# GpSimd drains in five turns of its tile loop where it drained in one

## The chip, the cores and the metric

The kernel runs on one core of a Trainium2 chip. The metric is the device time of one execution in microseconds (us). The profile comes from one execution; its times are counted from the first instruction of the program. TensorE is called PE, VectorE DVE, ScalarE ACT, GpSimd POOL and SyncE SP.

## The reference

A gated cross-attention block and a gated mixture of experts, in float32, on 8 batches of 256 rows of 256 columns:

```python
x = x + jnp.tanh(g_xattn[0]) * _L0_xattn_ref(_layernorm(x, axis=-1), ctx_1024, ctx_1024, Wq, Wk, Wv)
x = x + jnp.tanh(g_ffn[0]) * _L0_ffn_ref(_layernorm(x, axis=-1), Wg, W1, b1, A1, B1, W2, b2, A2, B2, W3, b3, A3, B3)
return x
```

The second line concerns us. Each of the 2048 rows is routed to two of eight experts by the two largest of eight scores. An expert is a gated network of width 512 with a low-rank addition to each of its three matrices:

```python
h1 = _lora_in(xf, W1, b1, A1, B1)
h3 = _lora_in(xf, W3, b3, A3, B3)
g = jax.nn.silu(h1) * h3
y_e = _lora_out(g, W2, b2, A2, B2)
y = jnp.einsum('te,ted->td', gates, y_e)
```

## The kernel before

The first third of the run (to about 117 us in the profile) computes the attention batch by batch and folds the low-rank factors into the experts' weights. Then comes the routing, and from there to the end a loop over 39 tiles (`NT_SLOTS`). A tile is up to 128 rows that go to one expert. The last few tiles of the list can be empty: their rows all point past the output, and are left out of the scatter.

The work of tile i is spread over the engines, each with its own instruction stream, with semaphores between them:

- POOL gathers the tile's rows from DRAM into one of four buffers `xg` (`gather`, an indirect DMA, L1056). Ahead of it a one-column copy puts the tile's row numbers into `colg` (L1034).
- PE transposes the gathered rows (`x_transposes`, L630), multiplies by the two upper matrices (`up`, L640), transposes the product of the two (L648) and multiplies by the lower matrix (`down`, L657).
- ACT and DVE split operands into high and low parts, add biases and apply the gate. ACT writes the scaled bias into one of two buffers `ys` (`scaled_bias`, L929). It first waits until the scatter of tile i - 2, which read the same buffer, has landed. DVE then adds the result of `down` into it (`result`, L1517).
- POOL copies the column of destination rows (L1067) and adds the 128 rows of `ys` into the output in DRAM (`scatter`, an indirect DMA with addition, L1079). Two tiles may add into the same output row, so scatter i waits until scatter i - 1 has landed (L1075). Landing here means that the DMA's semaphore is complete.
- SP loads the biases of coming tiles, 640 KB each, one for each tile (L440, L465). Each load waits for the landing of an earlier scatter. The last of them is issued at 235.8 us.

POOL's loop is written out turn by turn. Turn i first gathers tile i + 3 (`XBUF` is 4), in the first three turns also does two pieces of weight work, and then scatters tile i - 1. So gathers and scatters are issued alternately by one engine, in this order, and whatever holds up POOL holds up both. PE meets the same order from the other side: in its tile i it transposes the rows of tile i + 1.

POOL also drains once in its loop: `pool.drain()` (L1101) is a POOL instruction that waits for no semaphore; the instructions behind it start when it ends. In the kernel before it stands at the end of turn 35 (`NT_SLOTS - XBUF`), behind the scatter of tile 34. From turn 36 on there is nothing left to gather. A further drain of each engine stands at the end of the program; the profile puts it on L91.

Of the kernel before, what the change touches and what calls it, by code (L numbers as in the profile page):

```python
# [42 lines left out]
NT_SLOTS = TOK * K // P + E - 1  # L43
XBUF = 4
# [36 lines left out]
def flamingo(nc, x, ctxT, wqkv, tables, mask, gates_in, w_all, lora, biases, wgT, ident_in, consts, out):  # L81
# [9 lines left out]
    with whole:  # L91
# [897 lines left out]
        def _(pool):  # L989
            def weight_lo(s, u, m):  # L990
                pool.wait_ge(s_wh, s * UNITS + m + 1)
                nc.gpsimd.tensor_tensor(w_dst(WL, s, m), stage[stage_of(s * UNITS + m)][:, :], w_dst(WH, s, m).bitcast(F32),  # L992
                                        ALU.subtract).then_inc(s_wl, 1)
# [44 lines left out]
            def gather(i):  # L1038

                q = i % XBUF  # L1040
                if i >= XBUF:
                    pool.wait_ge(s_xT, i - XBUF + 1)
                    pool.wait_ge(s_gs, i - XBUF + 1)
                if i == 0:
                    pool.wait_ge(s_col, 1)
                    pool.wait_ge(s_store, 32 * (B - 1))
                    pool.wait_ge(s_gates_d, 16)
                else:
                    if i == NA:
                        pool.wait_ge(s_eid, 2)  # L1050
                        pool.wait_ge(s_rows, 2)
                    one_column(colg, gidxA if i < NA else gidxB, i, v1 if i == 1 else place(i))
                if i == NA:
                    pool.wait_ge(s_store, 32 * B - 16)
                    pool.wait_ge(s_gates_d, 32)
                nc.gpsimd.indirect_dma_start(out=xg[q][:], out_offset=None, in_=xn2_d[0:JA * P, :] if i < NA else xn2_d,  # L1056
                                             in_offset=bass.IndirectOffsetOnAxis(ap=colg[:, i:i + 1], axis=0)
                                             ).then_inc(s_xg[q], 16)
# [3 lines left out]
            def scatter(i):  # L1062

                p = i % 2
                if i in (0, NA):
                    pool.wait_ge(s_routed, 1 if i < NA else 2)
                nc.gpsimd.tensor_copy(cols[:, i:i + 1], (sidxA if i < NA else sidxB)[:, bass.ds(place(i), 1)]).then_inc(s_col, 1)  # L1067
                column[0] += 1
                if i == NT_SLOTS - 1:
                    pool.wait_ge(s_ys, i + 1)  # L1070
                if i == 0:
                    pool.wait_ge(s_store, 32 * (B - 1))
                    pool.wait_ge(s_last, 16)
                else:
                    pool.wait_ge(s_scat[1 - p], 16 * ((i + p) // 2))  # L1075
                pool.wait_ge(s_col, column[0])  # L1076
                if i < NT_SLOTS - 1:
                    pool.wait_ge(s_ys, i + 1)  # L1078
                nc.gpsimd.indirect_dma_start(out=out_rows, out_offset=bass.IndirectOffsetOnAxis(ap=cols[:, i:i + 1], axis=0),  # L1079
                                             in_=ys[p][:], in_offset=None, bounds_check=last_row,  # L1080
                                             oob_is_err=False, compute_op=ALU.add).then_inc(s_scat[p], 16)
# [10 lines left out]
            for i in range(NT_SLOTS):  # L1092
                if i + XBUF - 1 < NT_SLOTS:
                    gather(i + XBUF - 1)
                if i < 3:
                    weight_lo(E - 1, 1, 2 * i)
                    weight_lo(E - 1, 1, 2 * i + 1)
                if i >= 1:
                    scatter(i - 1)
                if i == NT_SLOTS - XBUF:  # L1100
                    pool.drain()  # L1101
            scatter(NT_SLOTS - 1)

# [511 lines left out]
```

## Time and profile before

| what | value |
|---|---|
| median of 3 runs | 328.14 us (328.02 to 329.46) |
| the profiled execution's own time | 328.63 us |
| its span, from first to last instruction | 326.8 us |
| granted clock of TensorE, mean | 0.976 |
| PE busy | 300.9 us, 92% |
| DVE busy | 248.6 us, 76% |
| ACT busy | 207.0 us, 63% |
| POOL busy | 210.5 us, 64% |
| 39 gathers, median from issue to landing | 3.3 us |
| 39 scatters, median from issue to landing | 4.3 us |

The profiled execution took 0.49 us more than the median; 1.8 us of it lie outside the span. Busy shares are means over stages that differ: they do not say what a stage is bound by. For that one reads the idle time of an engine and what ended it. POOL's drains are instructions of its sequencer, and their time is not in its busy time.

### The profile page before, as it was taken

Reading aid. Unit: us, or ns where it says so; the run is one execution under the profiler, and the core shown is the slowest. Engines: PE = TensorE matmul, PEld = TensorE weight load, DVE = VectorE, ACT = ScalarE, POOL = GpSimd, SP = SyncE. Lnnn points to the kernel's source line nnn. Section 1 sums busy time; section 2 is a strip of 40 time slices with the busy share of each in tenths; the row PEclk is TensorE's granted clock in tenths of the full one; section 3 lists DMA queues with packets and bytes.
Section 4 is the critical chain, followed back from the end, with each engine's and each line's share of the span. In section 5 each row is a group of like instructions: output and inputs, shape, how many; then the busy total and the mean of one; then the engine's idle time right before and its main releaser. Section 6 shows DMA issues by size and latency. Waiting matters only on the chain. (4 is left out here: it accounts for less than half of the span.)

```text
span 326.8 us, 7436 instructions
## 1 busy us (share of the span) xinstructions
PE 300.9 (92%) x1755; PEld 231.7 (71%) x1755; DVE 248.6 (76%) x607; ACT 207.0 (63%) x486; POOL 210.5 (64%) x246
## 2 busy tenths in 40 slices
PE   8669989989999698999999999999999999999992
PEld 4548778777887555876777667677777777777761
DVE  2678879878899988787998877577777777786771
ACT  5625756656679648769657657475675575576562
POOL 2447878967986169776474756466567767676344
PEclk9979999997999969999999999999999999999998
DMA  7957998999884248676665667576553233433300
GB/s 254 391 153 217 283 256 275 279 264 261 262 235 131 67 143 274 203 213 196 154 192 149 189 157 211 132 204 203 138 135 52 49 56 59 67 48 47 50 0 0
DMA packets 30424, 54.35 MB, mean 166 GB/s; under 512 B 7232, under 2 KB 15808, under 8 KB 30112
## 3 DMA queue, kind: packets, MB, share of 16 engines
q1 hardware_dynamic: 14672, 36.10, 34.7%
q0 software_dynamic: 7488, 9.36, 16.8%
q10 hardware_dynamic: 8224, 8.42, 8.3%
q8 instruction: 17, 0.28, 0.4%
q14 instruction: 23, 0.19, 0.2%
HBM read 41.92 MB, written 10.65 MB: 161 GB/s over the span
## 5 line engine op out<-in xcount | busy, mean ns | idle before, releaser
L1079 POOL DMA_INDIRECT out<-ys,cols x39 | 63.5, 1629 | 54.7 <-DMA out<-ys,cols 42.2
L883 ACT ACTIVATE gh<-bank 128x512 fp32r<-128x512 f32 x39 | 23.4, 599 | 54.6 <-PE bank L648 54.4
L640 PE MATMUL bank<-WH,xh 128*128 x156 | 55.8, 439 | 0.0
L1056 POOL DMA_INDIRECT xg<-xn_rows,colg x39 | 41.2, 1056 | 20.5 <-POOL colg L1034 10.3
L992 POOL TENSOR_TENSOR WL<-stage,WH 128x512 bf16<-128x512 f32 x38 | 48.0, 1282 | 8.2 <-ACT WH L752 8.1
L640 PE MATMUL bank<-WH,xl 128*128 x156 | 49.0, 395 | 0.0
L640 PE MATMUL bank<-WL,xb 128*128 x156 | 47.2, 384 | 0.0
L752 ACT ACTIVATE WH<-stage 128x512 fp32r<-128x512 f32 x38 | 22.9, 628 | 18.2 <-DVE stage L1112 14.9
L640 PEld LDWEIGHTS bank<-WH,xl 128*128 128x128 f32 x156 | 29.2, 188 | 6.8 <-DVE xl L1495 0.4
L657 PE MATMUL bank<-WH,gh 128*128 x156 | 32.1, 327 | 1.4 <-ACT gh L883 1.4
L1499 DVE TENSOR_TENSOR gl<-bank,gh 128x512 fp32r<-128x512 f32 x39 | 26.9, 688 | 7.9 <-ACT gh L883 7.4
L1511 DVE TENSOR_TENSOR g<-g,h 128x512 f32<-128x512 f32 x39 | 27.1, 694 | 5.0 <-ACT h L945 0.6
L1505 DVE TENSOR_TENSOR h<-bank,BA 128x512 f32<-128x512 f32 x23 | 15.9, 692 | 17.9 <-PE bank L640 16.0
L657 PEld LDWEIGHTS bank<-WH,gh 128*128 128x128 f32 x156 | 24.0, 190 | 7.4 <-issue 2.1
L1517 DVE SCALAR_TENSOR_TENSOR ys<-bank,gsel,ys 128x256 f32<-128x256 f32 x39 | 18.9, 483 | 10.5 <-ACT ys L929 9.0
L657 PE MATMUL bank<-WH,gl 128*128 x156 | 25.0, 282 | 0.8 <-DVE gl L1499 0.8
L648 PEld LDWEIGHTS bank<-ident,g 128*128 128x128 f32 x156 | 19.2, 140 | 8.5 <-DVE g L1511 1.5
L640 PEld LDWEIGHTS bank<-WH,xh 128*128 128x128 f32 x156 | 24.0, 189 | 1.6 <-issue 0.4
L945 ACT ACTIVATE h<-h 128x512 f32<-128x512 f32 x39 | 24.9, 637 | 0.1
L1112 DVE TENSOR_TENSOR stage<-bank,stage 128x512 f32<-128x512 f32 x38 | 24.7, 677 | 0.3 <-DMA stage<-w_all_in 0.2
L887 ACT ACTIVATE gb<-gh 128x512 bf16<-128x512 f32 x39 | 24.9, 638 | 0.0
L640 PEld LDWEIGHTS bank<-WL,xb 128*128 128x128 bf16 x156 | 9.0, 98 | 21.3 <-issue 21.3
(229 smaller groups left out, 711.7 us busy)
## 6 DMA issues: line engine op xcount, KB each, us to landing
BB<-biases_in SPq DMA_DIRECT2D x16, 640.0 KB, 4.0
stage<-w_all_in SPq DMA_DIRECT2D x38, 256.0 KB, 4.5
BA<-biases_in SPq DMA_DIRECT2D x8, 640.0 KB, 4.0
WL<-w_all_in SPq DMA_DIRECT2D x10, 256.0 KB, 4.5
LS<-WH SPq DMA_DIRECT2D x45, 48.0 KB
xn_rows<-xn ACTq DMA_DIRECT2D x8, 256.0 KB, 4.7
out<-x ACTq DMA_DIRECT2D x7, 256.0 KB, 2.5
cx<-ctxT_in ACTq DMA_DIRECT2D x6, 256.0 KB, 6.1
```

The source lines that it names most:

```text
L640: last = nc.tensor.matmul(dst[:, :], lhs[p][:, c * P:(c + 1) * P], W[:, bass.ds(e * (UNITS * UC) + (2 * kind + c) * UC, HID)], start=(part ...
L657: last = nc.tensor.matmul(pY[:, 0:D], lhs[:, c * P:(c + 1) * P], W[:, bass.ds(e * (UNITS * UC) + 4 * UC + c * D, D)], start=(part == 0 and ...
L752: nc.scalar.activation(w_dst(WH, s, m), stage[stage_of(s * UNITS + m)][:, :], ACT.Copy).then_inc(s_wh, 1)
L883: nc.scalar.activation(gh[:], pG[:, :], ACT.Copy).then_inc(s_gh, 1)
L887: nc.scalar.activation(gb[:], gh[:].bitcast(F32), ACT.Copy).then_inc(s_gb, 1)
L945: nc.scalar.activation(h1[:], h1[:], ACT.Silu).then_inc(s_silu, 1)
L992: nc.gpsimd.tensor_tensor(w_dst(WL, s, m), stage[stage_of(s * UNITS + m)][:, :], w_dst(WH, s, m).bitcast(F32), ALU.subtract).then_inc(s_wl, 1)
L1056: nc.gpsimd.indirect_dma_start(out=xg[q][:], out_offset=None, in_=xn2_d[0:JA * P, :] if i < NA else xn2_d, in_offset=bass.IndirectOffsetOn ...
L1079: nc.gpsimd.indirect_dma_start(out=out_rows, out_offset=bass.IndirectOffsetOnAxis(ap=cols[:, i:i + 1], axis=0), in_=ys[p][:], in_offset=No ...
L1112: nc.vector.tensor_tensor(stage[b][:, :], pW[m % 2][:, :], stage[b][:, :], ALU.add).then_inc(s_add, 1)
L1499: nc.vector.tensor_tensor(gl[:], pG[:, :], gh[:].bitcast(F32), ALU.subtract).then_inc(s_gl, 1)
L1511: nc.vector.tensor_tensor(g[:], g[:], h1[:], ALU.mult).then_inc(s_g, 1)
```

## The change

In the loop over the turns of POOL, the drain at the end of turn 35 is replaced by a drain at the end of each turn whose number leaves 3 when divided by 8. These are turns 3, 11, 19, 27 and 35. So the drain behind the scatter of tile 34 stays, and four more stand behind the scatters of tiles 2, 10, 18 and 26. Nothing else differs.

```diff
                 if i >= 1:
                     scatter(i - 1)
-                if i == NT_SLOTS - XBUF:
+                if i % 8 == 3:
                     pool.drain()
             scatter(NT_SLOTS - 1)
```

## Rows read from the trace of the kernel before

**Rows 1.** Stretches: engines' busy us, PE's granted clock, DMA share, GB/s.

```profile
20.92:24.33 3.41, 3.41 (x12) 2.47 (x11) 2.87 (x11) 1.86 (x4) 1.42 (x2) 0.50 0.15 29
170.00:207.00 37.00, 36.14 (x223) 26.97 (x222) 28.38 (x70) 22.16 (x56) 20.62 (x29) 1.00 0.65 174
275.00:304.00 29.00, 29.00 (x181) 22.10 (x180) 21.29 (x36) 18.23 (x48) 19.81 (x24) 1.00 0.36 54
```

**Rows 2.** Waits, 136 to 245 us: engine, line, releaser: us, times, longest.

```profile
POOL out L1079 <- DMA out<-ys,cols: 30.8, 18, 3.5
```

**Rows 3.** POOL, turn 11 and next: start, us, instruction, idle before, releaser.

```profile
190.09 1.96 POOL L1079 DMA_INDIRECT out<-ys,cols  x1 [2.05 <-DMA out<-ys,cols]
...
192.53 1.01 POOL L1056 DMA_INDIRECT xg<-xn_rows,colg  x1 [0.27 <-POOL colg L1034]
193.55 0.19 POOL L1067 COPY cols<-sidxA 128x1 uint32 x1
195.04 1.60 POOL L1079 DMA_INDIRECT out<-ys,cols  x1 [1.30 <-DMA out<-ys,cols]
```

**Rows 4.** Landing after issue: scatters at 190.09, 304.77, 323.68; gather at 238.17.

```profile
DMA to landing us min/median/max: 4.7/4.7/4.7
...
DMA to landing us min/median/max: 3.9/3.9/3.9
...
DMA to landing us min/median/max: 2.7/2.7/2.7
...
DMA to landing us min/median/max: 3.8/3.8/3.8
```

**Rows 5.** POOL's timeline in turn 19 and the next: scatters, then a gather.

```profile
230.70 1.65 POOL L1079 DMA_INDIRECT out<-ys,cols  x1 [1.12 <-DMA out<-ys,cols]
...
236.09 1.60 POOL L1079 DMA_INDIRECT out<-ys,cols  x1 [2.07 <-DMA out<-ys,cols]
...
238.17 1.01 POOL L1056 DMA_INDIRECT xg<-xn_rows,colg  x1 [0.27 <-POOL colg L1034]
```

**Rows 6.** PE's timeline: the transposes of tiles 24 and 31.

```profile
241.99 0.33 PE L630 MATMUL bank<-ident,xg 128*128 128x128 f32 x1
...
275.89 0.38 PE L630 MATMUL bank<-ident,xg 128*128 128x128 f32 x2
```

**Rows 7.** Drains of POOL by line: operation, count, ns min/median/max, first and last start.

```profile
L1101 POOLq DRAIN  x1: 7947/7947/7947, 304.5 to 304.5; - x1
...
L91 POOLq DRAIN  x1: 3147/3147/3147, 323.5 to 323.5; - x1
```

**Rows 8.** The chain that ended last, its last piece: start, us, what.

```profile
323.46 1.79 POOLq L91
```

**Rows 9.** POOL's timeline from the scatter of tile 34 to that of 38.

```profile
304.77 1.60 POOL L1079 DMA_INDIRECT out<-ys,cols  x1 [1.23 <-DVE ys L1517]
313.22 0.18 POOL L1067 COPY cols<-cst 128x1 uint32 x1 [6.85 <-issue]
314.22 1.59 POOL L1079 DMA_INDIRECT out<-ys,cols  x1 [0.81 <-DVE ys L1517]
...
323.68 1.57 POOL L1079 DMA_INDIRECT out<-ys,cols  x1 [1.71 <-DMA out<-ys,cols]
```

**Rows 10.** POOL's timeline in turn 3 and the next: the two scatters.

```profile
147.48 1.61 POOL L1079 DMA_INDIRECT out<-ys,cols  x1 [1.16 <-DMA out<-ys,cols]
...
152.34 1.60 POOL L1079 DMA_INDIRECT out<-ys,cols  x1 [1.56 <-DMA out<-ys,cols]
```

**Rows 11.** POOL's timeline in turn 27 and the next: scatter, then gather of tile 31.

```profile
267.06 1.60 POOL L1079 DMA_INDIRECT out<-ys,cols  x1 [1.24 <-DMA out<-ys,cols]
...
269.14 1.39 POOL L1056 DMA_INDIRECT xg<-xn_rows,colg  x1 [0.27 <-POOL colg L1034]
```

**Rows 12.** DVE's timeline: the results of tiles 34 and 38.

```profile
303.44 0.48 DVE L1517 SCALAR_TENSOR_TENSOR ys<-bank,gsel,ys 128x256 f32<-128x256 f32 x1
...
321.30 0.48 DVE L1517 SCALAR_TENSOR_TENSOR ys<-bank,gsel,ys 128x256 f32<-128x256 f32 x1 [1.30 <-PE bank L657]
```

## Prediction

> **What bounds the kernel now.** I read the table of stretches first. From 275 to 304 us PE is busy all of the time [rows 1]: that part of the tile loop runs at PE's pace. From 170 to 207 us it is busy 36.14 of 37 us [rows 1], so something else takes a little. The list of waits names it: between 136 and 245 us POOL's scatters wait 18 times, 30.8 us in all, for the scatter before them to land [rows 2]. The timeline shows the rhythm of that stage: the scatter at 190.09 us lands 4.7 us later, and the next one starts at 195.04, 0.25 us after it landed [rows 3, 4]. Each scatter starts when the one before has landed, and POOL issues the next gather about 2 us behind a scatter. So a delay of one scatter is handed on to all gathers and scatters behind it.
>
> PE has no reserve against this chain. The gather of tile 24 starts at 238.17 us and lands 3.8 us later, at 241.97; PE starts on its rows at 241.99 [rows 4 to 6]. So what the chain of scatters loses before 238 us, PE loses too, and behind that tile PE works at its own pace with nothing to make the time up by. Later there is reserve: the gather of tile 31 starts at 269.14 us, 6.75 us ahead of its transposes [rows 6, 11].
>
> **What a drain costs.** The trace shows two drains on POOL with DMAs ahead of them. One starts at 304.5 and takes 7.95 us, so it ends at 312.45 [rows 7]; the other starts at 323.46 and takes 3.15, so it ends at 326.61 [rows 7, 8]. Each stands right behind a scatter, at 304.77 and 323.68 us, whose own records last 1.60 and 1.57 us [rows 9]. These scatters land 3.9 and 2.7 us after their start, at 308.67 and 326.38 [rows 4]. So the drains end 3.8 and 0.23 us after the landing. What differs is what POOL has issued: ahead of the first drain 39 gathers and 35 scatters, 74 indirect DMAs; between the two only 4. Then 3.8 / 74 = 0.051 us for each DMA, and 0.23 / 4 = 0.057, alike within the rounding of the rows. I take from this that a drain waits for the landing of the last DMA and then for 0.051 us for each DMA issued since the drain before. Two points do not prove it.
>
> Other readings set the ends. Counted from the end of the scatter's own record, 306.37 and 325.25 us, the drains last 6.08 and 1.36 us longer: a line through both has 0.067 us for each DMA and 1.09 us fixed, with no wait for landing. This is the low end.
>
> The Trainium skill (Perfetto Trace Analysis, DMA Instruction — SWDGE (GPSIMD)) says that such a record ends when the last descriptor is built and not when the data has moved. A drain that empties only the engine would by this rule fall to the low end; no run here has yet shown whether it waits for the data.
>
> **The change, part by part.** Nothing is removed: 35 leaves 3 when divided by 8, so the drain behind tile 34 stays. Four are added, at the end of turns 3, 11, 19 and 27. Queued behind each on POOL are the gather of four tiles on, whose landing PE's transposes wait for, and the next scatter, whose landing ACT's scaled bias, the next scatter and SP's bias loads wait for. The drain ahead of turn 3's counts 10 DMAs (7 gathers, 3 scatters), the others 16.
>
> When a drain ends, POOL must still do what it now does while the scatter lands. The drain of before ends at 312.45 us, the column copy behind it starts at 313.22, 0.77 later, and the scatter 1.00 after that [rows 7, 9]. With a gather between: 0.77 to the first copy, 0.19 for it, 0.27 to the gather, 1.02 to the second copy and 1.00 to the scatter [rows 3], 3.25 us in all. Before, the scatter came 0.25 after the landing. So a drain moves the next scatter by 3.25 - 0.25 = 3.0 us and its 0.051 a DMA.
>
> - Turn 3: 3.0 + 0.5 = 3.5 us. At the low end the drain ends 1.6 + 1.09 + 0.67 = 3.36 us after the scatter at 147.48; the next one starts at 154.09, not 152.34 [rows 10]: 1.75 us.
> - Turn 11: 3.0 + 0.8 = 3.8 us. Low end: 190.09 + 3.76 + 3.25 = 197.10, not 195.04 [rows 3]: 2.06 us.
> - Turn 19: 3.8 us. Low end: 230.70 + 7.01 = 237.71, not 236.09 [rows 5]: 1.62 us.
> - Given back: SP's bias loads start when a scatter lands. The scatter behind a drain now starts some 3 us later, with the load nearly done. In this stage the DMA engines are busy 0.65 of the time and a scatter lands in 4.7 us; later 0.36 and 3.9 us [rows 1, 4]. I take 0.7 of these 0.8 us for the scatters behind the first two drains; the gather that decides behind turn 19 does not wait for a landing. Together -1.4 us (bounds 0 and -1.6).
> - Turn 27: the drain ends 3.9 + 0.8 = 4.7 us after the scatter at 267.06, and the gather of tile 31 comes 1.23 us behind it, at 272.99, 3.85 later than now [rows 11]. 2.9 us are left to the transposes at 275.89 [rows 6], and a gather took 3.8 us where DMA was busier [rows 4]. Between 0 and 0.9; I take 0.3.
> - Turn 35: with 16 DMAs in place of 74 the drain ends 3.9 + 0.8 us after 304.77, at 309.5. The scatters of tiles 35 to 37 follow their results; that of tile 38 waited for the landing before it until 323.68 [rows 9]. Its result is ready at 321.78, and the scatter of tile 34 began 0.85 after its own (303.92 to 304.77) [rows 9, 12], so 322.63 is possible: -1.05 us. The end of the program follows that scatter.
>
> Sum: 3.5 + 3.8 + 3.8 - 1.4 + 0.3 - 1.05 = +8.95 us. On the profiled execution's 328.63 that is 337.6; on the median, 0.49 lower, **337.1 us**. With a wait for landing and 0.2 behind it, whatever the count, it is 1.5 less; without the gain in landing 1.4 more.
>
> Not in the sum: PE may now stand still for over 3 us in one piece (turn 11's next gather moves from 192.53 to 196.8). Earlier in the run the granted clock was 0.50 (1.2 GHz) for 3.41 us from 20.92 us [rows 1], just behind an idle stretch. Such a stretch would cost up to 1.7 us, and the one behind turn 19 is not made up. This belongs to the upper end.
>
> **The rivals.**
>
> - *No wait for landing (low end).* For it: a drain need not know of the DMA engines. Against it: it needs a fixed 1.09 us which the other reading does without. 1.75 + 2.06 + 1.62 - 0.7 - 1.05 = +3.7, **331.8 us**.
> - *Only the first drain is dear.* The 6.08 us would be paid once, whatever the count, and 1.36 by each later one. Turn 3: 147.48 + 1.6 + 6.08 + 3.25 = 158.41, +6.07; turns 11 and 19: +1.26 and +0.82; less 0.8 and 1.05: +6.3, **334.4 us**. For it: the order of the two drains fits. Against it: the last one ends just behind the landing. The Trainium skill (GPSIMD Engine Reference, 2.1 Instruction dispatch) gives about 6 us for the first call of a freshly loaded kernel on this engine; the 6.08 us agree with it, and the two drains of before cannot part this from a count.
> - *Every drain in the loop costs the same 3.8 us behind the landing.* 6.8 three times, less 1.4, and 3.9 in turn 27; nothing at the end: +22.9, **351 us**. Against it: the last drain's 0.23.
> - *The other side: the drains are hidden.* If a drain ends with the scatter's own record, 1.6 us after its start, and all the excess of turn 35 came from the count, the next scatter is ready when the one before lands. The point is 195.04 - 3.25 = 191.79, 1.70 us after the scatter at 190.09 (1.61 in turn 3) [rows 3, 10]. Then nothing is lost and the end gains 1.05: **327.1 us**. Against it: both drains run on past the record, by 1.36 us even with 4 DMAs.
>
> **How the numbers follow.** My forecast 0.50, with its own range from 335.5 to 340.5 (the shorter tail, and the clock); no wait for landing 0.20; only the first dear 0.10; the same for all 0.08; hidden 0.12. From 331 to 341 us the range holds the first three, 0.80, and leaves out the last two. A half per cent (1.64 us) is about what a measurement can tell from no change here. Hidden drains land inside that or, with a little more at the end, just beyond it: faster 0.03, same 0.09. All else is slower: 0.88.
>
> **What would show it.** Five drains in POOL's stream. Those of turns 11 and 19 should last about 5.7 us, from 0.2 ahead of the scatter to 0.8 behind its landing, turn 3's a little less, and turn 35's about 5.0 in place of 7.95. PE should stand for some 3 us ahead of the transposes of tiles 15 and 23, waiting for a gather, and the loop from tile 24 on should look as before, some 10 us later. The last scatter should start 1 us earlier against its result. I am wrong if the drains in the middle end with the scatter's record, if turn 35's still takes 8 us, or if PE does not wait for the gathers.

## The result and the profile after

The changed kernel takes 337.28 us (median of 6 runs, 335.04 to 338.51) against 328.73 for the kernel before beside it (median of 6): a ratio of 1.026 [1.0212, 1.0308], or 8.55 us more. The forecast was 337.1. A ratio, here and below, is of fast runs with fast runs, so it and the us worked out from it can differ a little from what the two medians give. The profiled execution of after is the longest of its six, 338.51 us with a span of 336.7, so it is 1.2 us above the median.

The drains of after, by line: operation, count, ns min/median/max, first and last start. Those of before are [rows 7].

```profile
L1101 POOLq DRAIN  x5: 4776/5336/5832, 145.4 to 316.2; - x5
...
L91 POOLq DRAIN  x1: 3142/3142/3142, 333.3 to 333.3; - x1
```

The five stand at 145.43, 190.02, 235.59, 276.64 and 316.24 us and last 5.34, 5.51, 5.83, 4.78 and 4.78 us. The one of turn 35 has shrunk from 7.95 to 4.78; the one at the end of the program is as it was.

POOL's timeline around the drains of turns 11 and 19 and at the end of after: start, us, instruction, idle before and releaser. It answers [rows 3, 5, 9].

```profile
190.25 1.60 POOL L1079 DMA_INDIRECT out<-ys,cols  x1 [1.95 <-DMA out<-ys,cols]
196.32 0.18 POOL L1034 CAST colg<-gidxA 128x1 uint32 x1 [4.46 <-issue]
197.01 1.00 POOL L1056 DMA_INDIRECT xg<-xn_rows,colg  x1 [0.51 <-POOL colg L1034]
198.02 0.19 POOL L1067 COPY cols<-sidxA 128x1 uint32 x1
199.03 1.60 POOL L1079 DMA_INDIRECT out<-ys,cols  x1 [0.82 <-issue]
...
235.83 1.70 POOL L1079 DMA_INDIRECT out<-ys,cols  x1 [1.17 <-DMA out<-ys,cols]
242.21 0.18 POOL L1034 CAST colg<-cst 128x1 uint32 x1 [4.68 <-issue]
242.90 1.01 POOL L1056 DMA_INDIRECT xg<-xn_rows,colg  x1 [0.51 <-POOL colg L1034]
...
316.46 1.60 POOL L1079 DMA_INDIRECT out<-ys,cols  x1 [0.81 <-DMA out<-ys,cols]
321.74 0.18 POOL L1067 COPY cols<-cst 128x1 uint32 x1 [3.67 <-issue]
...
333.56 1.57 POOL L1079 DMA_INDIRECT out<-ys,cols  x1 [1.71 <-DMA out<-ys,cols]
```

In before the cast, the gather and the copy ran while the scatter landed, and the next scatter came 0.25 us behind the landing. Now they stand behind the drain. The scatter at 190.25 lands 4.6 us later; the drain ends at 195.53, and the next scatter starts at 199.03, 4.2 us behind the landing and 3.50 behind the end of the drain. Behind the drain at 316.24 the idle time of 3.67 us costs nothing: the scatter of tile 37 waits for its result again at 330.09 us, so POOL has caught up by then.

The waits of after between 136 and 250 us: engine, line, releaser: us, times, longest. They answer [rows 2].

```profile
POOL out L1079 <- DMA out<-ys,cols: 28.3, 16, 4.1
...
POOL colg L1034 <- issue: 13.4, 3, 4.7
...
PE bank L630 <- DMA xg<-xn_rows,colg: 7.1, 4, 3.3
```

The second line is new: three idle stretches, 13.4 us, behind the three drains. The drain itself is not named; a wait on POOL that the profile puts down to "issue" behind a drain is the drain. The third line is PE's wait for gathers, which in before was 0.9 us in the same stretch. In PE's timeline its two long pieces are the first transposes of tiles 15 and 23, four tiles on from turns 11 and 19:

```profile
199.88 0.44 PE L630 MATMUL bank<-ident,xg 128*128 128x128 f32 x2 [2.78 <-DMA xg<-xn_rows,colg]
...
245.75 0.69 PE L630 MATMUL bank<-ident,xg 128*128 128x128 f32 x2 [3.31 <-DMA xg<-xn_rows,colg]
```

The stretches of after, with the columns of [rows 1]:

```profile
170.00:207.00 37.00, 32.98 (x189) 24.29 (x188) 25.56 (x63) 19.63 (x49) 19.64 (x28) 0.95 0.60 165
200.84:204.25 3.41, 3.41 (x14) 2.39 (x13) 1.81 (x3) 2.17 (x6) 2.33 (x4) 0.50 0.48 77
245.21:248.63 3.42, 2.88 (x9) 1.90 (x9) 0.42 (x1) 2.15 (x6) 2.71 (x4) 0.50 0.34 38
275.00:304.00 29.00, 28.58 (x174) 21.09 (x172) 19.83 (x35) 17.68 (x47) 16.08 (x21) 1.00 0.30 46
```

PE is busy 32.98 us where it was busy 36.14. Its granted clock is 0.50 (1.2 GHz) for 3.4 us at both long stalls, from 1.0 us behind the end of the first and from 0.5 us ahead of the end of the second. From 275 us on PE is again busy nearly all of the time.

Where the time went along the loop is read from the starts of the first transposes of the tiles, in us from the start of the span. Beside before and after stand six traces that have nothing added ahead of tile 24 that takes over 0.05 us: before, a copy of it, and four kernels of the next section (no drain in the loop, one more drain in scatter(28), the wait in turn 27, the single drain at turn 37).

| tile | before | copy of before | the six, lowest to highest | their mean | after | after less the mean |
|---|---|---|---|---|---|---|
| 0 | 121.14 | 120.18 | 117.57 to 121.14 | 119.49 | 118.31 | -1.18 |
| 14 | 191.75 | 191.49 | 190.14 to 191.98 | 191.15 | 192.14 | 0.99 |
| 16 | 201.38 | 201.13 | 199.83 to 201.58 | 200.86 | 206.35 | 5.49 |
| 22 | 232.28 | 234.42 | 232.28 to 235.14 | 233.58 | 237.48 | 3.91 |
| 24 | 241.99 | 244.12 | 241.99 to 244.90 | 243.49 | 251.93 | 8.44 |
| 31 | 275.89 | 277.87 | | | 285.70 | |
| 34 | 290.38 | 292.41 | | | 301.53 | |
| 38 | 309.86 | 311.81 | | | 320.91 | |

The large steps are where they were forecast, behind turns 11 and 19. That behind turn 3 is small: 1 us at tile 14, or 2 if one counts from tile 0, where after is 1.2 us early, long before its first drain. A small step lies behind turn 27 (tiles 31 to 34 take 15.83 us, in before 14.50). The six are 3.6 us apart at tile 0 and 2.9 at tile 24, where they have done the same work. So one execution tells a term only to some us, and the medians judge the sum.

### The profile page after: what moved, and what is told of

The parts are those of the page before. It is cut to its first block and busy times, and to the rows that moved or that the text cites. A ratio compares the mean times of both kernels' runs of the same rounds, so it can differ in the third digit from the quotient of the medians.

```text
span 336.7 us, 7440 instructions
## 1 busy us (share of the span) xinstructions
PE 304.4 (90%) x1755; PEld 232.1 (69%) x1755; DVE 248.1 (74%) x607; ACT 207.6 (62%) x486; POOL 208.2 (62%) x246
## 5 line engine op out<-in xcount | busy, mean ns | idle before, releaser
L1056 POOL DMA_INDIRECT xg<-xn_rows,colg x39 | 40.2, 1032 | 21.4 <-POOL colg L1034 11.3
L640 PE MATMUL bank<-WH,xl 128*128 x156 | 49.7, 400 | 0.0
L640 PE MATMUL bank<-WL,xb 128*128 x156 | 48.0, 390 | 0.0
L657 PE MATMUL bank<-WH,gl 128*128 x156 | 25.7, 288 | 1.2 <-DVE gl L1499 1.1
```

The source lines that it names most:

```text
L640: last = nc.tensor.matmul(dst[:, :], lhs[p][:, c * P:(c + 1) * P], W[:, bass.ds(e * (UNITS * UC) + (2 * kind + c) * UC, HID)], start=(part ...
L657: last = nc.tensor.matmul(pY[:, 0:D], lhs[:, c * P:(c + 1) * P], W[:, bass.ds(e * (UNITS * UC) + 4 * UC + c * D, D)], start=(part == 0 and ...
```

## The experiments

Each kernel is the kernel before with one edit. The line numbers of scatter, drain and result shift by two where lines are put in.

**One drain alone, in turn 11.**

```diff
-                if i == NT_SLOTS - XBUF:
+                if i in (11, 35):
                     pool.drain()
```

> Drains at turns 11 and 35 only. If each drain in the middle costs on its own what the trace of the changed kernel shows (the next scatter 3.9 us later, 0.7 of it given back by the landing of that scatter), and the shorter drain of turn 35 gives back 1.05, the kernel takes +2.1 us over the kernel before. The drain of turn 11 counts 26 DMAs (15 gathers, 11 scatters) and should end 1.2 us behind the landing of the scatter ahead of it, that of turn 35 counts 48 and should end 2.3 us behind; if the tail has a fixed size, 0.7 and 3.8. Rival: only the last drain ahead of tile 24 reaches PE, and one at turn 11 is made up by then: -1.0 us.

It took 331.49 us against 330.40, ratio 1.0033 [0.9988, 1.0077]: 1.1 us more (-0.4 to 2.5). The interval holds the 2.1 that was expected, and also no change; it leaves out the rival's -1.0. Its drains and the first transposes of tile 15:

```profile
L1101 POOLq DRAIN  x2: 5912/5965/6018, 189.1 to 307.8; - x2
```

```profile
199.38 0.48 PE L630 MATMUL bank<-ident,xg 128*128 128x128 f32 x1 [3.92 <-DMA xg<-xn_rows,colg]
```

The first drain, with 26 DMAs ahead of it, ends 1.11 us behind the landing, the second, with 48, 2.01 us. So the tail goes with the number of DMAs since the last drain. PE's stall is there, and a low clock behind it, yet the median is only 1.1 us up. From tile 14 to 16 PE loses 6.5 us against both executions of before (16.18 against 9.62 and 9.64); from tile 16 to 24 it gets 2.0 to 4.3 back (38.65 against 40.61 and 42.98). The chain of scatters makes its delay up there: the scatter of tile 11 starts 3.7 us later than in the mean of the six, that of tile 18 at 232.25, where the six have 230.58 to 234.36. In between its seven scatters land in 31.8 us taken together, and in 33.8 to 37.7 in the six. At tile 24 PE is 1.8 us behind the mean of the six.

**The same four drains, but inside scatter(), ahead of the wait for the result, where the scatter before has landed.** The drain of turn 35 is kept.

```diff
                 pool.wait_ge(s_col, column[0])
+                if i in (2, 10, 18, 26):
+                    pool.drain()
```

> The four added drains stand inside the scatters of tiles 2, 10, 18 and 26, behind the wait for the scatter before and behind the column copy, and just ahead of the issue. There the scatter before has landed, and only the gather of the same turn is under way. If the price is the work that POOL must redo behind a landing (3.25 to 3.5 us), the scatter comes only 1.1 to 2.0 us later than in the kernel before, and the whole is +2.8 us (4.7 less 0.9 by quicker landings and 1.05 at the end). If the price is the drain as such, it is as much as in the changed kernel, +8.6 us.

It took 331.84 us against 330.40, 1.0073 [1.0032, 1.0114]: 2.4 us more (1.1 to 3.8), where 2.8 was expected; the rival of 8.6 falls.

```profile
L1078 POOLq DRAIN  x4: 801/1360/1423, 148.8 to 274.4; - x4
```

With 9 DMAs ahead the drain lasts 0.80 us, with 16 it lasts 1.36 to 1.42: some 0.085 us for each. All scatters have landed when it starts, and the last gather lands 0.25 to 0.73 us later. The next scatter starts 1.6, 2.2 and 2.2 us behind the landing. So drains with nearly the same counts, in all else like the change, cost 2.4 us where those at the ends of the turns cost 8.55. The place decides, not the drain.

**A wait for the landing in place of the four drains.** The drain of turn 35 is kept.

```diff
+                if i in (3, 11, 19, 27):
+                    pool.wait_ge(s_scat[(i - 1) % 2], 16 * ((i - 1) // 2 + 1))
                 if i == NT_SLOTS - XBUF:
```

> No drain in turns 3, 11, 19 and 27, but a wait for the landing of the scatter of that turn in their place; the drain of turn 35 stays. If the price is the lost overlap, the next scatter starts 3.5 us behind that landing (in the changed kernel about 4.0 to 4.2), so the middle costs 1.9 us less than in the changed kernel, and the end, where the drain again counts 74 DMAs, 1.05 more: +7.7 us over the kernel before. If the price is the drain's own work, the wait costs little, as the next scatter waits for the same landing anyway: +0 to +1 us.

It took 338.06 us against 330.40, 1.0212 [1.0135, 1.0288]: 7.0 us more (4.5 to 9.5), where 7.7 was expected; the rival of 0 to 1 falls. POOL's timeline in turn 11 and the next:

```profile
191.67 1.60 POOL L1079 DMA_INDIRECT out<-ys,cols  x1 [2.81 <-DMA out<-ys,cols]
196.96 0.18 POOL L1034 CAST colg<-gidxA 128x1 uint32 x1 [3.69 <-DMA out<-ys,cols]
197.63 1.00 POOL L1056 DMA_INDIRECT xg<-xn_rows,colg  x1 [0.49 <-POOL colg L1034]
198.65 0.19 POOL L1067 COPY cols<-sidxA 128x1 uint32 x1
199.64 1.60 POOL L1079 DMA_INDIRECT out<-ys,cols  x1 [0.81 <-issue]
```

This is the picture of after, without a drain: the next scatter starts 3.4 to 3.8 us behind the landing, PE stands for 3.20 and 2.79 us ahead of tiles 15 and 23, and its clock falls behind both. So most of the loss is the lost overlap: whatever holds POOL till the landing costs it. (After has 8.55 with the gain at its end, which this kernel lacks.)

**No drain in the loop.** One stands ahead of the first gather instead, where no indirect DMA has been issued.

```diff
+            pool.drain()
             gather(0)
...
-                if i == NT_SLOTS - XBUF:
-                    pool.drain()
```

> No drain in the tile loop, but one ahead of the first gather, at about 115 us, when no indirect DMA has been issued. If a drain costs 0.05 us for each DMA since the one before, the one ahead of the loop takes 0.2 us or less, and the one at the end of the program counts 78 and ends 3.9 us behind the landing of the last scatter; that scatter starts 0.85 us behind its result, so the kernel takes +2.65 us. If the tail grows with the time since the drain before and not with the count (3.8 us over 304 us), the drain ahead of the loop takes 1.4 us. If it has a fixed size in the loop only, the drain at the end stays 0.2 us behind the landing: -1.0 us.

It took 334.92 us against 330.40, 1.0148 [1.0077, 1.022]: 4.9 us more (2.5 to 7.3); 2.65 was expected.

```profile
L1085 POOLq DRAIN  x1: 46/46/46, 112.7 to 112.7; - x1
...
L91 POOLq DRAIN  x1: 8236/8236/8236, 325.1 to 325.1; - x1
```

A drain with no DMA ahead takes 0.05 us, 112.7 us after the start of the span; so the time since the last drain is no cause. (The drains of after with 16 DMAs ahead agree: 40 to 46 us after the one before, all end 0.70 us behind the landing.) Without a drain in the loop the one at the end of the program has all 78 ahead of it. It ends 5.30 us behind the landing of the last scatter, and this stands at the end of the chain. It is more than the 78 x 0.051 = 4.0 by which it was forecast. So the drain of turn 35 in before earns some 5 us: it pays the count where PE's work hides it.

**Each drain of after doubled.**

```diff
-                if i == NT_SLOTS - XBUF:
+                if i % 8 == 3:
+                    pool.drain()
                     pool.drain()
```

> The changed kernel with each of its five drains doubled. If a drain waits for the landing and for the count, the second of each pair has neither and lasts 0.2 us or less, and the time is that of the changed kernel within its scatter. If each drain has a price of its own, the second lasts 0.4 us or more, and the middle is that much longer three times.

One run, 341.2 us: above the 335.0 to 338.5 of after, within which it was expected; one run on another chip can't tell whether that is more than scatter. The drains:

```profile
L1101 POOLq DRAIN  x5: 4738/4892/5849, 144.9 to 318.3; - x5
...
L1102 POOLq DRAIN  x5: 47/47/47, 150.3 to 323.1; - x5
```

The second drain of each pair takes 0.05 us. A drain has no price of its own: it pays for what was issued since the last one.

**A drain at turns 3 and 35; a single drain at turn 37; a copy of before.**

```diff
-                if i == NT_SLOTS - XBUF:
+                if i in (3, 35):
```

```diff
-                if i == NT_SLOTS - XBUF:
+                if i == 37:
```

> Drains at turns 3 and 35 only, so that of turn 35 counts 64 DMAs. The drains seen so far fit two passes of 0.0415 us for each DMA, the first from the end of the scatter's record, the second when the first is done and the last DMA has landed. By this the drain of turn 35 ends 1.6 + 2 x 2.66 = 6.9 us after the start of the scatter ahead of it, which is 3.05 us behind a landing at 3.85. With 0.051 us for each DMA behind the landing it is 3.3 us, with the 0.044 that the drains of 16 show 2.8 us. The drain of turn 3 counts 10: 0.45 us behind the landing by all of them but the first reading (0.51).

> One drain in the loop, at the end of turn 37 in place of 35. It counts 76 DMAs, where 74 took 3.85 us behind the landing and the drain at the end of the program took 5.3 for 78. If the price of one DMA grows with the count, its tail is about 4.6 us; if it is the end of the program that makes the 78 dear, about 3.9 us (0.051 each). The drain at the end counts 2: 0.1 us behind the landing.

> The kernel before, unchanged, for a second trace of it. The one shown has its first transposes of the loop at 121.1 us and those of the last tile 188.7 us later; the changed kernel has 118.3 and 202.6, and the kernel without drains in the loop 117.6 and 195.1. If the loop of a kernel varies by some us from run to run with the landings, this copy lies between 188 and 196 us; if the kernel before has the shorter loop by itself, it has 188 to 190 again.

One run each: 328.67 us (before 328.22), 335.11 and 331.1 (before 329.88). The drains of the kernel with turns 3 and 35:

```profile
L1101 POOLq DRAIN  x2: 5699/6410/7122, 144.5 to 305.4; - x2
```

The second one, with 64 DMAs ahead, ends at 312.52 us, 6.90 us after the start of the scatter at 305.62 and 3.06 behind its landing. That is what two passes over the DMAs give (the table below), as expected before it ran, and neither 3.3 nor 2.8. With a drain in turn 3 PE comes to tile 14 at 191.84 us, as in before (191.75) and its copy (191.49), though its loop began 3.9 and 2.9 us earlier; to tile 24 it comes at 242.83, in the midst of the six. So the single run does not resolve the price of turn 3.

With the drain at turn 37, here by line and in the chain of waits (start, us, what):

```profile
L1101 POOLq DRAIN  x1: 8072/8072/8072, 317.0 to 317.0; - x1
```

```profile
316.96 1.79 POOLq L1101
318.75 6.31 issue
```

A drain with 76 DMAs ahead ends 5.11 us behind the landing, like the one with 78 at the end of the program. It is no trait of the program's end, and both sizes that were expected, 4.6 and 3.9, are too low. The 6.31 us behind the scatter's own record are 76 x 0.083. The copy of before has a drain of 7946 ns in turn 35, where before has 7947: the drain repeats to 1 ns. The loop's length does not: 191.6 us between its first and last transposes, where before has 188.7.

**One drain more, in scatter(28), where PE is full.**

```diff
                 pool.wait_ge(s_col, column[0])
+                if i == 28:
+                    pool.drain()
```

> The kernel before with one drain more, inside the scatter of tile 28, behind the wait for the scatter before and the column copy; the drain of turn 35 stays. In this stretch the gathers are 4 us ahead of PE. The added drain counts 61 DMAs (33 gathers, 28 scatters) and should end 2.6 us behind the landing of the gather of tile 32; the scatter comes some 4 us later and POOL makes that up at 0.7 us a tile. The drain of turn 35 then counts 13 and ends 0.6 us behind its landing, so the last scatter starts 0.85 us behind its result: -1.0 us against the kernel before. Rival: the 4 us reach PE or the biases, and it is +1 to +3 us.

It took 328.54 us against 329.88, ratio 0.9994 [0.9958, 1.003]: no difference (-1.4 to 1.0). The interval holds the 1.0 less that was expected, and of the rival's 1 to 3 more only the lower end. POOL's drain by line, and the last scatter in its timeline:

```profile
L1078 POOLq DRAIN  x1: 5047/5047/5047, 275.5 to 275.5; - x1
```

```profile
323.40 1.57 POOL L1081 DMA_INDIRECT out<-ys,cols  x1 [1.71 <-DMA out<-ys,cols]
```

With 61 DMAs ahead it takes 5.05 us, 4.04 of them behind the landing of the last gather, where 2.6 was expected. It lets the drain of turn 35 take 4.68 us in place of 7.95, and the last scatter starts 0.82 us behind its result, as forecast for after. What that gains is given back in part: PE stands for 0.5 us at tile 33. This version is faster than after and not to be told from before.

**A wait for the landing in turn 27 alone.**

```diff
+                if i == 27:
+                    pool.wait_ge(s_scat[(i - 1) % 2], 16 * ((i - 1) // 2 + 1))
```

> The kernel before with one wait more, at the end of turn 27, for the landing of that turn's scatter. The next scatter and the gather of tile 31 then come some 3 us later, as in the turns of the middle. If PE's reserve there (the gather of tile 31 starts 6.75 us ahead of its transposes and lands in 3 to 4) hides it, the time is that of the kernel before: 0 to +0.5 us. If a lost overlap costs the same wherever it is, +3 us.

It took 329.87 us against 328.22, 1.0035 [1.0005, 1.0066]: 1.15 us more (0.2 to 2.2). In its timelines POOL loses the overlap, and PE starts on tile 31 with no idle time ahead:

```profile
271.79 0.18 POOL L1034 CAST colg<-cst 128x1 uint32 x1 [2.93 <-DMA out<-ys,cols]
```

```profile
276.75 0.38 PE L630 MATMUL bank<-ident,xg 128*128 128x128 f32 x2
```

So the rival of 3 us falls, and the forecast of 0 to 0.5 is a little short. This execution, at 329.83 us as long as its median, shows no loss on PE: tiles 31 to 34 take 14.44 us, in before 14.50. Where the median's 1.15 us go stays open.

## Why the prediction was right, step by step

**A drain waits for the landing and then for a time that grows with the count.** Right; the runs show it with ten counts. The last column is a rule that I fitted after the first runs; only the 64 was forecast by it. It has two passes of 0.0415 us for each indirect DMA since the last drain, the first from the end of the scatter's own record (1.6 us after its start), the second when the first is done and the last DMA has landed.

| kernel, place | DMAs ahead | us behind the landing | by the rule |
|---|---|---|---|
| no drain in the loop, ahead of gather 0 | 0 | 0.05 in all | 0 |
| after, end of program | 4 | 0.20 | 0.17 |
| after, turn 3 | 10 | 0.46 | 0.42 |
| after, turns 11, 19, 27 and 35 | 16 | 0.70 | 0.66 |
| turn 11 alone | 26 | 1.11 | 1.08 |
| turn 35 of that kernel | 48 | 2.01 | 1.99 |
| turns 3 and 35, turn 35 | 64 | 3.06 | 3.07 |
| before, turn 35 | 74 | 3.86 | 3.89 |
| turn 37 alone | 76 | 5.11 | 5.15 |
| no drain in the loop, end of program | 78 | 5.30 | 5.33 |

That the drains wait for the landing is seen best with 16 ahead: the scatters land 3.84 to 4.89 us after their start, and all four drains end 0.70 behind that. The 4 are scatters alone, of the 16 half are gathers, and one rule fits both. At 76 and 78 the scatters land sooner (2.7 us after their start), so less of the first pass is hidden. The drains inside scatter() have no record of a scatter to wait for, and show both passes from their own start: 1.36 us for 16 and 5.05 for 61, 0.083 to 0.085 for each, with the last gather landed within the first pass. Where it lands only 0.73 us after the start, just behind the first pass, the drain takes 1.42 us and ends 0.70 behind the landing, as those of after do. What the engine does in these passes no run shows; the rule is a fit. The prediction's 0.051 us for each DMA was mis-sized: two drains of before gave a slope through the tail, which holds neither below (0.044 at 16) nor above (0.068 at 78). For the change it mattered little, 0.70 us in place of 0.8; it was what made the forecast for the kernel without a drain too low.

**The rivals.** "Hidden" falls with the four added drains, which end 0.46 to 0.70 us behind the landing. "No wait for landing" falls with the drains of 16: it gives 1.09 + 16 x 0.067 = 2.2 us behind the end of the scatter's record, and those of after take 2.9 to 3.9, the longer the later their scatter lands. From 48 DMAs on its line lies within 0.2 us of the drains, so these alone would not have parted the two. "Only the first drain is dear" falls with the five drains of after, of which the first (5.34 us) is not the longest. "Each drain costs the same" falls with the doubled drains (0.05 us for the second) and with turn 35, whose drain takes 4.78 us with 16 DMAs ahead and 7.12 with 64. The Trainium skill (GPSIMD Engine Reference, 2.1 Instruction dispatch) gives some 6 us for the first call of a freshly loaded kernel on this engine; no drain here shows it: a first drain took 0.05 us with nothing ahead and 5.34 with ten DMAs. The Trainium skill (Perfetto Trace Analysis, DMA Instruction — SWDGE (GPSIMD)) has the record of such a DMA end when its descriptors are built; the trace agrees, with scatters' records of 1.6 us that land 2.7 us or more after their start. The drain goes beyond the record: it waits for the landing.

**The way out of the drain, 3.25 us.** It is 3.50 in turn 11 (195.53 to 199.03): the cast comes 0.79 behind the drain, and a gather behind it stands 0.51 after the cast, not 0.27. The next scatters start 4.0, 4.2 and 4.2 us behind the landing where 0.25 was normal, so the delays are 3.7, 4.0 and 4.0 us; 3.5, 3.8 and 3.8 were forecast.

**Given back, 1.4 us.** The scatters behind the drains of turns 3 and 11 land in 3.9 and 3.8 us; those in the same places of before took 4.8 and 4.5. That is 1.6 us. But the landings behind them vary too, and the forecast had left them out: the fifteen scatters of tiles 3 to 17 land in 73.3 us taken together, in the six in 73.5 to 79.9 (mean 76.4), and in the kernel with doubled drains in 77.4.

**The clock, left out of the sum.** It did fall, to 0.50 at both stalls. From tile 15 to 16 and from 23 to 24 PE then takes 6.46 and 6.18 us where 4.8 is usual. Behind turn 11 this can be made up in part, as the kernel with turn 11 alone showed; behind turn 19 it is not, since from tile 24 on PE sets the pace. There after takes 14.45 us from tile 22 to 24, where the six take 9.65 to 10.46. This is a term of about +1.3 us that the sum did not have, and it was named as the upper end.

**Turn 27, 0.3 us.** The gather of tile 31 costs nothing: from tile 24 to 31 after takes 33.77 us and before 33.90. But in after tiles 31 to 33 take 1.3 us longer. ACT's and PE's timelines there, and the scatter's landing in the chain that ended last (start, us, what):

```profile
290.98 0.51 ACT L929 ACTIVATE ys<-BA,gsel 128x256 f32 x1 [2.50 <-DMA out<-ys,cols]
292.14 0.60 ACT L883 ACTIVATE gh<-bank 128x512 fp32r<-128x512 f32 x1 [0.64 <-issue]
```

```profile
293.00 0.76 PE L657 MATMUL bank<-WH,gh 128*128 x4 [0.40 <-ACT gh L883]
```

```profile
285.11 5.42 DMA out<-ys,cols
```

The delayed scatter, started at 285.11, lands 5.4 us later; ACT's scaled bias waits 2.50 us for it, and ACT's next conversion, for which PE waits, stands in the same queue behind that. The prediction named the scaled bias among those who wait, and priced only the gather. This comes with the slow landing and not with every drain in turn 27: in the kernel with doubled drains, that with waits in four turns and that with the wait in turn 27 the same scatter lands in 3.8 to 4.0 us, and tiles 31 to 34 take 14.4 to 14.5 us.

**The end, -1.05 us.** Right. DVE's timeline has the result that the last scatter of after sends:

```profile
332.25 0.48 DVE L1517 SCALAR_TENSOR_TENSOR ys<-bank,gsel,ys 128x256 f32<-128x256 f32 x1 [1.29 <-PE bank L657]
```

It is ready at 332.73, and the scatter starts at 333.56, 0.83 behind it, where it was 1.90 behind in before [rows 9, 12].

**The sum.** Against the mean of the six, the profiled execution of after is 3.9 us behind at tile 22 and loses 4.5 more to tile 24; tiles 31 to 34 add 1.3, and from tile 38 to the end it takes 15.80 us, 1.2 less than before. That makes 8.5, and the medians differ by 8.55. The forecast of 8.95 had the drain, the places and the end right, and each delay of a scatter within 0.2 us. How these delays add up was not right. The prediction had every delay handed on to all behind it, so its first two drains cost 3.5 + 3.8 - 1.4 = 5.9 us at tile 22. The execution of after shows 3.9 there (2.3 to 5.2 against each of the six), the kernel with doubled drains 5.8, and with turn 11 alone PE is 1.8 us behind at tile 24, where the term gives 3.8 - 0.7 = 3.1. The sum also left out the clock (1.3 us, behind turn 19) and had 0.3 for turn 27 where this execution has 1.3. These errors are of opposite sign and of some 2 us each, so part of the closeness of 8.95 to 8.55 is luck. Why the chain of scatters makes up more in some executions than in others no run shows.

## What to carry to other kernels

A GpSimd drain behind an indirect DMA is a wait for that DMA to land and for a price on each one issued since the last drain, so put it where the engine's next instructions have reserve, or ahead of a wait that would come anyway: the same four drains cost 2.4 us more than before inside scatter() and 8.55 at the ends of the turns. Price a drain by what it keeps the engine from doing meanwhile, here the issue of the next gather and scatter, before its own length. And when no drain stands in the loop, look at the one at the end of the program: it collects the whole count, and nothing hides it.

## What was not expected of the hardware

- The price of a drain is 0.083 us for each indirect DMA since the last one, up to half of it hidden while the last DMA lands: a drain lasts 0.05 us with none ahead and 8.24 us with 78.
- A low clock where the engine is not the bound costs little: behind turn 11, with a stall of 3.92 us and 0.50 behind it, PE lost 6.5 us in two tiles and got 2.0 to 4.3 back by tile 24, against the two executions of before.
